# A fused transformer block on eight cores: the input loads repacked into wider rows

## The chip, the cores and the metric

The kernel runs on the 8 cores of one Trainium2 chip; each core computes the output of 128 of the 1,024 tokens, and the cores do not talk to each other. The metric is the device time of the slowest core in microseconds. Before the change it is 155.51 us, the median of three runs (154.64 to 155.65).

## The reference

One block with adaptive layer norm. A condition vector `c` gives six vectors of modulation; `c` is passed through SiLU and multiplied by `wmod`:

```
mod = (silu(c) @ wmod).reshape(2, 6, 1, 512)        # sa, ca, ga, sb, cb, gb
h = layernorm(x) * (1 + ca) + sa                    # x: [2, 512, 512]
x = x + ga * attention(h)                           # 32 heads, latent queries and keys, rotary part
h = layernorm(x) * (1 + cb) + sb
x = x + gb * ffn(h)                                 # 512x512 matrix, a bias, a low-rank part
```

A core needs the keys of all 512 tokens of its batch row, but only the queries of its own 128. So it needs all four 128-token tiles of `x` at the start: its own (`x_own`), and the three others (`x_rest`). It also needs two of the six modulation vectors at once: the scale `ca` and the shift `sa`, each a product with a 512x512 slice of `wmod` (`wm_a`).

## The kernel before, in words

There is no scheduler: five engines run lists of instructions written by hand, and semaphores order them. What matters here is the opening, the first 25 us. After it a loop of 32 slots (one per head) runs scores, softmax, transposes and projections, and keeps TensorE busy almost without a gap.

The opening goes as follows.

- **Loads.** SyncE (`sp`, queue q1) issues `small_in` (35 KB, which holds `c`), `x_own` (256 KB), the identity matrix `ident` (64 KB, rows of 512 bytes), four pieces of `wm_a` (256 KB each), `w_l` (640 KB, the latent weights), the other four pieces of `wm_a`, and then the weights of the loop. ScalarE (`act`, queue q10) issues three loads for `x_rest` (L918), 256 KB each.
- **Warming.** TensorE runs 16 matmuls on `ones` into a bank that nobody reads (`keep_warm`, L396), then waits. Such fillers stand at several places.
- **SiLU rows.** VectorE takes the statistics of `x_own` (L667), waits for `ident`, and makes four diagonal tiles of SiLU values (L686). TensorE multiplies `ones` with them (L417), so that each row of a bank holds the whole SiLU vector.
- **Tokens.** The own tile is normalised and transposed (L413), then 12 fillers stand behind the waits for the other tiles and for the first piece of `wm_a`, then the 12 transposes of the other three tiles, then 9 fillers behind the waits for the next pieces of `wm_a`.
- **Modulation.** VectorE reduces each piece of `wm_a` against the SiLU rows (L700): first the scale piece, then the shift piece of a 128-column chunk `c`, for four chunks. ScalarE applies scale and shift to chunk `c` of the transposed tokens (L942), and TensorE multiplies it with `w_l` (L433, L437).
- **Queries and keys.** From the latents the first queries and keys are made (L355, L360, and so on), and the loop starts.

Of the kernel before, what the change touches and what calls it, by code (L numbers as in the profile page):

```python
# [9 lines left out]
B, S, H = 2, 512, 512  # L10
NH = 32
QR, KVR, RD, ND, VD = 192, 64, 64, 128, 128
P = 128
KT = S // P
HC = H // P
# [5 lines left out]
SECTIONS = 6  # L21
SCALING = (ND + RD) ** -0.5
EPS_LN, EPS_RMS = 1e-5, 1e-6
SHIFT_A, SCALE_A, GATE_A, SHIFT_B, SCALE_B, GATE_B = range(SECTIONS)
# [3 lines left out]
KEEP_WARM_EARLY = 3  # L28
# [21 lines left out]
SUMMED_IN = {GATE_A: (2, 3, 4, 5), SHIFT_B: (10, 11, 11, 12), GATE_B: (15, 15, 18, 18), SCALE_B: (23, 26, 30, 31)}  # L50


def build(nc, x, small, w_lat, wq_pack, rope_pack, wv_pack, wo_pack, w_mod, w_mod_a,
          lora_a, lora_b, lora_w, w_ffn, bias, ident_in, rope_k, out):
    fp32 = mybir.dt.float32
    f32r = mybir.dt.float32r
# [5 lines left out]
    with ctx:  # L62
        def sb(name, shape, dt=fp32, where=ctx):
            return where.enter_context(nc.sbuf_tensor(name, shape, dt))

        def sem(name):
            return ctx.enter_context(nc.semaphore(name))
# [3 lines left out]
        x_own = sb("x_own", [P, H])  # L71
# [35 lines left out]
        x_rest = sb("x_rest", [P, KT - 1, H], where=first)  # L107
# [26 lines left out]
        wo_in = sb("wo_in", [P, 2, GH, H])  # L134

        early_mod = ExitStack()
        wm_a = sb("wm_a", [P, 2, HC, H], where=early_mod)
        early_mod.close()
        wo_hi = sb("wo_hi", [P, WO_RING, H], f32r)
        wo_lo = sb("wo_lo", [P, WO_RING, H], f32r)  # L140
# [19 lines left out]
        turn_bank, q_lat_bank, silu_bank = ps[0:4], ps[4], ps[5]  # L160
# [3 lines left out]

        ld_small, ld_ident, ld_lat, ld_rope, ld_bias, ld_lora, ld_ffn, stored = (
            sem(n) for n in ("ld_small", "ld_ident", "ld_lat", "ld_rope", "ld_bias", "ld_lora", "ld_ffn", "stored"))
        ld_x = [sem(f"ld_x{t}") for t in range(KT)]
        ld_mod = [[sem(f"ld_mod{s}_{k}") for k in range(HC)] for s in range(SECTIONS)]
        ld_wq, ld_rw, ld_wvo = ([sem(f"{n}{g}") for g in range(G)] for n in ("ld_wq", "ld_rw", "ld_wvo"))

# [43 lines left out]
        def tokens(t):  # L214
            return x_own[:, :] if t == 0 else x_rest[:, t - 1, :]
# [55 lines left out]
        def wait_count(eng, semaphore, count):  # L271
            if count > 0:
                eng.wait_ge(semaphore, count)

        @block.sync
        def _(sp):
            def load_wq(g):
                if g >= RAW_WQ:

                    sp.wait_ge(absorbed, g - RAW_WQ + 1)  # L280
                    sp.wait_ge(rope_lo_ready, 2 * (g - RAW_WQ + 1))
                sp.dma_start(rope_in[:, g % RAW_WQ], rope_pack[g]).then_inc(ld_rw[g], 16)
                sp.dma_start(wq_in[:, g % RAW_WQ], wq_pack[g]).then_inc(ld_wq[g], 16)

            def load_wo(g):
                if g >= 2:

                    sp.wait_ge(v_done, g - 1)
                    sp.wait_ge(wo_lo_ready, GH * (g - 1))
                sp.dma_start(wv_in[:, g % 2], wv_pack[g]).then_inc(ld_wvo[g], 16)  # L290
                sp.dma_start(wo_in[:, g % 2], wo_pack[g]).then_inc(ld_wvo[g], 16)

            def load_mod(section, sections_before):

                wait_count(sp, mod_summed, sections_before)
                for k in range(HC):
                    sp.dma_start(wm[:, k, :], w_mod[section, :, k, :]).then_inc(ld_mod[section][k], 16)

            sp.dma_start(small_in[:, :], small).then_inc(ld_small, 16)
            sp.dma_start(x_own[:, :], x[0:P, :]).then_inc(ld_x[0], 16)  # L300
            sp.dma_start(ident[:, :], ident_in).then_inc(ld_ident, 16)
            for c in range(HC):
                for place, section in enumerate((SCALE_A, SHIFT_A)):
                    sp.dma_start(wm_a[:, place, c, :], w_mod_a[place, c]).then_inc(ld_mod[section][c], 16)
                if c == 1:
                    sp.dma_start(w_l[:, :, :], w_lat).then_inc(ld_lat, 16)
            load_wq(0)
            sp.dma_start(ropek[:, :, :, :], rope_k).then_inc(ld_rope, 16)
            for g in range(1, 4):
                load_wq(g)  # L310
            load_mod(GATE_A, 0)
            load_wq(4)
            load_wq(5)
            load_wo(0)
            load_wo(1)
            for g in range(6, G):
                load_wq(g)
            for g in range(2, G):

                if g <= 4:  # L320
                    load_mod((SHIFT_B, GATE_B, SCALE_B)[g - 2], g - 1)
                load_wo(g)
                if g == 5:
                    sp.dma_start(bias_b[:, :], bias.partition_broadcast(P)).then_inc(ld_bias, 16)
                    sp.dma_start(lora_a_sb[:, :, :], lora_a).then_inc(ld_lora, 16)
                    sp.dma_start(lora_b_sb[:, :], lora_b).then_inc(ld_lora, 16)
                    sp.dma_start(lora_w_sb[:, :], lora_w).then_inc(ld_lora, 16)
                    sp.dma_start(w_ffn_sb[:, :, :], w_ffn).then_inc(ld_ffn, 16)
            for k, cols in enumerate(PIECES):
                sp.wait_ge(y_ready, k + 1)  # L330
                sp.dma_start(out[:, cols], y[:, cols]).then_inc(stored, 16)
            sp.wait_ge(stored, 16 * len(PIECES))

        @block.tensor
        def _(pe):
# [50 lines left out]
            def turn_query(g, half=0):  # L386
                count, heads, _, bank = query_part(g, half)
                pe.wait_ge(q_roped, count)
                for h in range(heads.start, heads.stop):
                    last = turn(bank[:, h * P:(h + 1) * P], qs[:, h, :], ident[:, :])  # L390
                last.then_inc(qt_done, 1)

            def keep_warm(count, bank=o_bank):

                for _ in range(count):
                    mm(bank[:, 0:P], ones[:, :], ones[:, :], start=True, stop=True)  # L396
# [13 lines left out]
            def turn_tokens(t):  # L410
                pe.wait_ge(xn_act if t < 2 else xn_dve, t + 1 if t < 2 else t - 1)
                for c in range(HC):
                    last = turn(turn_bank[c][:, t * P:(t + 1) * P], xn[:, t, c * P:(c + 1) * P], ident[:, :])  # L413
                last.then_inc(turned, 1)
# [1 line left out]
            pe.wait_ge(diag_ready, HC)  # L416
            mm(silu_bank[:, :], ones[:, :], h_t[:, 0, :], start=True, stop=True).then_inc(silu_rows, 1)  # L417
            turn_tokens(0)
            for t in range(1, KT):
                pe.wait_ge(ld_x[t], 16)  # L420
                keep_warm(KEEP_WARM_EARLY)
            pe.wait_ge(ld_mod[SCALE_A][0], 16)
            keep_warm(KEEP_WARM_EARLY)
            for t in range(1, KT):
                turn_tokens(t)
            for section, c in ((SHIFT_A, 0), (SCALE_A, 1), (SHIFT_A, 1)):
                pe.wait_ge(ld_mod[section][c], 16)
                keep_warm(KEEP_WARM_EARLY)

            pe.wait_ge(ld_lat, 16)  # L430
            for c in range(HC):
# [205 lines left out]
        def _(dve):  # L637
            v = nc.vector
            chain = [0]

            def link(ins):

                chain[0] += 1
                ins.then_inc(dve_step, 1)
                dve.wait_ge(dve_step, chain[0])
# [16 lines left out]
            def norm_tokens(n):  # L662

                tiles = (range(1), range(1, KT))[n]
                for t in tiles:
                    dve.wait_ge(ld_x[t], 16)
                    last = v.bn_stats(stats[:, t, :], tokens(t))  # L667
                link(last)
                for t in tiles:
                    last = v.bn_aggr(mv[:, t, :], stats[:, t, :])  # L670
                last.then_inc(var_ready, 1)
# [23 lines left out]
                                ALU.subtract, ALU.mult).then_inc(xn_dve, 1)  # L695
            dve.wait_ge(silu_rows, 1)
            for c in range(HC):
                for place, section in enumerate((SCALE_A, SHIFT_A)):
                    dve.wait_ge(ld_mod[section][c], 16)
                    v.tensor_tensor_reduce(wm_a[:, place, c, :], wm_a[:, place, c, :], silu_bank[:, :], 1.0, (1.0, 0.0)[place],  # L700
                                           ALU.mult, ALU.add, accum_out=mod_col[:, place, c:c + 1]).then_inc(mod_ready, 1)

            def absorbed_low(g):
# [25 lines left out]
            def query_low(g, half=0):  # L729
                count, _, cols, bank = query_part(g, half)  # L730
                dve.wait_ge(q_hi_ready, count)
                v.tensor_tensor(q_lo[:, g % 2, cols], bank[:, cols], q_hi[:, g % 2, cols].bitcast(fp32),
                                ALU.subtract).then_inc(q_lo_ready, 1)
# [34 lines left out]
            def keys_low(k):  # L768
                _, keys, _ = key_half(k)
                dve.wait_ge(kt_hi_ready, k + 1)  # L770
                v.tensor_tensor(kt_lo[:, keys], kt_bank[k][:, 0:2 * P], kt_hi[:, keys].bitcast(fp32),
                                ALU.subtract).then_inc(kt_lo_ready, 1)
# [141 lines left out]
        @block.scalar  # L914
        def _(act):
            a = nc.scalar
            for t in range(1, KT):
                a.dma_start(x_rest[:, t - 1, :], x[t * P:(t + 1) * P, :]).then_inc(ld_x[t], 16)  # L918
            act.wait_ge(ld_small, 16)
            a.activation(e_col[:, :], c_in[:, :], ACT.Exp, scale=-1.0).then_inc(e_ready, 1)  # L920
            def deviations(n):
# [350 lines left out]
```

## Time and profile before

| what | us |
|---|---|
| median of three runs | 155.51 |
| the profiled execution's own time | 154.15 |
| its span on the slowest core (core 5) | 152.4 |
| spans of the other cores | 150.3 to 151.6 |
| TensorE busy on core 5 | 142.6 (94%) |
| VectorE busy | 121.1 (79%) |
| ScalarE busy | 98.5 (65%) |
| GpSimd busy | 83.5 (55%) |

The profiled execution is 1.36 us shorter than the median of the runs, and 1.75 us of its 154.15 lie outside the span. The page shows core 5, the slowest; the other cores can be asked for one by one, and that matters here, since core 5 is not like the others in its opening. Times below are from the start of a core's span.

### The profile page before, as it was taken

How to read it: one execution, taken by the hardware profiler on the slowest of the kernel's cores; microseconds unless marked ns; L12 is line 12 of the kernel's file. 1: busy time of each engine (PE TensorE's matmuls, PEld its weight loads, DVE VectorE, ACT ScalarE, POOL GpSimd, SP SyncE). 2: the span in 40 equal slices, each digit the busy share in tenths (PEclk: the TensorE clock that was granted, in tenths of full speed). 3: DMA queues.
4: the chain of work that ended last, by engine and by line, in shares of the span. 5: the costliest groups of instructions: out<-in, count | busy, mean ns of one | idle time of the engine just before them, and what ended most of it. 6: DMA issues, size and time to landing. Idle time of an engine off the chain costs nothing.

```text
span 152.4 us, 2687 instructions; the slowest of 8 cores (150.3 to 152.4 us)
## 1 busy us (share of the span) xinstructions
PE 142.6 (94%) x889; PEld 121.7 (80%) x889; DVE 121.1 (79%) x270; ACT 98.5 (65%) x219; POOL 83.5 (55%) x90
## 2 busy tenths in 40 slices
PE   7869999799898898999899999999999999999993
PEld 7739998688787677888788887888888876889892
DVE  0299706956999989999999899899799899669723
ACT  3332517479595699787778676878796869772300
POOL 1000056916873877747775766867766887554300
PEclk9968999999999999999999999999999999999999
DMA  3899993793499895080866005964978607100002
GB/s 106 222 311 302 320 342 95 215 307 158 137 317 303 306 318 209 0 344 0 169 199 260 0 0 131 239 256 136 245 287 249 261 0 282 62 0 4 0 0 69
DMA packets 10381, 27.27 MB, mean 179 GB/s; under 512 B 1408, under 2 KB 2048, under 8 KB 9216
## 3 DMA queue, kind: packets, MB, share of 16 engines
q1 hardware_dynamic: 9936, 26.32, 53.7%
q10 hardware_dynamic: 432, 0.79, 1.7%
q8 instruction: 7, 0.11, 0.3%
q14 instruction: 6, 0.05, 0.1%
HBM read 26.84 MB, written 0.26 MB: 178 GB/s over the span
## 4 chain that ended last, share of the span: by engine, by line
PE 70%; DVE 18%; DMA 4%; issue 3%; ACT 2%; SPq 0%
PE ps L501 9%; PE ps L487 7%; PE ps L515 5%; PE ps L471 4%; PE ps L477 4%; PE ps L474 4%; DMA x_own<-in_x 4%; PE ps L396 4%; PE ps L530 4%; PE ps L532 3%; PE ps L531 3%; PE ps L355 3%; DVE mod_sum L660 3%; PE ps L437 2%; PE ps L630 2%
## 5 line engine op out<-in xcount | busy, mean ns | idle before, releaser
L1175 POOL TENSOR_TENSOR wo_lo<-wo_in,wo_hi 128x512 fp32r<-128x512 f32 x29 | 37.7, 1302 | 12.1 <-ACT wo_hi L1025 12.1
L1183 POOL TENSOR_TENSOR probs<-probs,row_rec 128x512 f32<-128x512 f32 x25 | 26.0, 1040 | 21.9 <-DVE row_rec L814 21.5
L1063 ACT ACTIVATE probs<-ps,neg_max 128x512 f32<-128x512 f32 x32 | 22.0, 688 | 11.0 <-DVE neg_max L846 10.3
L846 DVE TENSOR_REDUCE neg_max<-ps 128x1 f32<-128x512 f32 x32 | 21.7, 678 | 2.7 <-PE ps L477 2.7
L823 DVE TENSOR_TENSOR pt_lo<-ps,pt_hi 128x512 fp32r<-128x512 f32 x32 | 21.8, 685 | 1.9 <-ACT pt_hi L1045 1.7
L1045 ACT ACTIVATE pt_hi<-ps 128x512 fp32r<-128x512 f32 x32 | 19.1, 597 | 6.5 <-PE ps L487 6.0
L1025 ACT ACTIVATE wo_hi<-wo_in 128x512 fp32r<-128x512 f32 x32 | 19.9, 629 | 1.1 <-DMA wo_in<-in_wo_pack 1.1
L487 PEld LDWEIGHTS ps<-ident,probs 128*128 128x128 f32 x128 | 15.9, 140 | 4.8 <-DVE probs L817 0.7
L487 PE MATMUL ps<-ident,probs 128*128 128x128 f32 x128 | 19.2, 272 | 0.3 <-DVE pt_lo L823 0.3
L396 PE MATMUL ps<-ones 128*128 128x128 f32 x98 | 14.8, 313 | 1.0 <-POOL eps_ln L1121 1.0
L396 PEld LDWEIGHTS ps<-ones 128*128 128x128 f32 x98 | 14.0, 227 | 1.0 <-POOL eps_ln L1121 1.0
L660 DVE SCALAR_TENSOR_TENSOR mod_sum<-wm,s_col,mod_sum 128x512 f32<-128x512 f32 x12 | 14.0, 1169 | 0.3
L471 PE MATMUL ps<-kt_hi,q_hi 128*128 128x512 f32 x32 | 14.2, 444 | 0.0
L530 PE MATMUL ps<-wo_hi,v_lo 128*128 128x512 f32 x28 | 12.3, 438 | 1.0 <-issue 1.0
L474 PE MATMUL ps<-kt_hi,q_lo 128*128 128x512 f32 x32 | 12.6, 395 | 0.0
L477 PE MATMUL ps<-kt_lo,q_hi 128*128 128x512 f32 x32 | 12.6, 393 | 0.0
L1151 POOL CAST wh<-rope_in 128x512 fp32r<-128x512 f32 x2 | 1.2, 610 | 18.0 <-DMA rope_in<-in_rope_pack 18.0
L532 PE MATMUL ps<-wo_hi,v_hi 128*128 128x512 f32 x28 | 11.0, 394 | 0.0
L531 PE MATMUL ps<-wo_lo,v_hi 128*128 128x512 f32 x28 | 11.0, 392 | 0.0
L501 PE MATMUL ps<-pt_lo,kc 128*128 128x512 f32 x32 | 9.3, 413 | 0.6 <-DVE pt_lo L823 0.6
L501 PE MATMUL ps<-pt_hi,kc 128*128 128x512 f32 x32 | 9.0, 403 | 0.0
L355 PEld LDWEIGHTS ps<-wq_in 128*128 128x128 f32 x64 | 8.1, 191 | 1.1 <-DVE wh L711 0.8
(160 smaller groups left out, 313.1 us busy)
## 6 DMA issues: line engine op xcount, KB each, us to landing
wo_in<-in_wo_pack SPq DMA_DIRECT2D x8, 1024.0 KB, 8.8
wq_in<-in_wq_pack SPq DMA_DIRECT2D x8, 512.0 KB, 11.4
wm<-in_w_mod SPq DMA_DIRECT2D x16, 256.0 KB, 6.1
wm_a<-in_w_mod_a SPq DMA_DIRECT2D x8, 256.0 KB, 9.7
rope_in<-in_rope_pack SPq DMA_DIRECT2D x8, 256.0 KB, 10.5
wv_in<-in_wv_pack SPq DMA_DIRECT2D x8, 256.0 KB, 4.5
w_ffn_sb<-in_w_ffn SPq DMA_DIRECT2D x1, 1024.0 KB, 11.2
x_rest<-in_x ACTq DMA_DIRECT2D x3, 256.0 KB, 6.2
```

The lines of the kernel that those rows point to most:

```text
L396: mm(bank[:, 0:P], ones[:, :], ones[:, :], start=True, stop=True)
L471: mm(bank[:, :], q_hi[:, g % 2, cols], kt_hi[:, :], start=True, stop=False)
L474: mm(bank[:, :], q_lo[:, g % 2, cols], kt_hi[:, :], start=False, stop=False)
L487: last = turn(t_bank[i % 2][:, j * P:(j + 1) * P], probs[:, i % PROBS, j * P:(j + 1) * P], ident[:, :])
L501: last = mm(pv_bank[:, :], kc[:, j, :], part[:, g % 2, j].rearrange("p h q -> p (h q)"), start=(part is pt_hi and j == 0), stop=(part is p ...
L823: v.tensor_tensor(pt_lo[:, g % 2, :, h, :], t_bank[i % 2][:, :].rearrange("p (j q) -> p j q", q=P), pt_hi[:, g % 2, :, h, :].bitcast(fp32) ...
L846: v.reduce_max(neg_max[:, i % PROBS:i % PROBS + 1], s_bank[i % 2][:, :], AX_X, negate=True).then_inc(max_ready, 1)
L1025: a.activation(wo_hi[:, m % WO_RING, :], wo_in[:, m // GH % 2, m % GH, :], ACT.Copy).then_inc(wo_hi_ready, 1)
L1045: a.activation(pt_hi[:, g % 2, :, h, :], t_bank[i % 2][:, :].rearrange("p (j q) -> p j q", q=P), ACT.Copy).then_inc(t_hi_ready, 1)
L1063: a.activation(probs[:, i % PROBS, :], s_bank[i % 2][:, :], ACT.Exp, bias=neg_max[:, i % PROBS:i % PROBS + 1], accum_out=row_sum[:, i % PR ...
L1175: gp.tensor_tensor(wo_lo[:, m % WO_RING, :], wo_in[:, m // GH % 2, m % GH, :], wo_hi[:, m % WO_RING, :].bitcast(fp32), ALU.subtract).then_ ...
L1183: gp.tensor_tensor(probs[:, n % PROBS, :], probs[:, n % PROBS, :], row_rec[:, n % PROBS:n % PROBS + 1].broadcast_to((P, S)), ALU.mult).the ...
```

## The change

Two loads are repacked on the host, and the code that issues and awaits them follows.

- The three loads of the other tiles (128 rows of 2 KB each) become one load of 128 rows of 6 KB, with one semaphore.
- The scale piece and the shift piece of a chunk (each 128 rows of 2 KB) become one load of 128 rows of 4 KB. Eight loads become four. VectorE waits once per chunk, for both pieces.
- TensorE's fillers in the opening: 12 stay 12 ahead of the transposes of the other tiles, and 9 become 6 after them.

```diff
-        ld_x = [sem(f"ld_x{t}") for t in range(KT)]
+        ld_own, ld_others, ld_mod_a = sem("ld_own"), sem("ld_others"), [sem(f"ld_mod_a{c}") for c in range(HC)]
...
-            sp.dma_start(x_own[:, :], x[0:P, :]).then_inc(ld_x[0], 16)
+            sp.dma_start(x_own[:, :], x).then_inc(ld_own, 16)
             sp.dma_start(ident[:, :], ident_in).then_inc(ld_ident, 16)
             for c in range(HC):
-                for place, section in enumerate((SCALE_A, SHIFT_A)):
-                    sp.dma_start(wm_a[:, place, c, :], w_mod_a[place, c]).then_inc(ld_mod[section][c], 16)
+                sp.dma_start(wm_a[:, c], w_mod_a[c]).then_inc(ld_mod_a[c], 16)
...
             turn_tokens(0)
-            for t in range(1, KT):
-                pe.wait_ge(ld_x[t], 16)
-                keep_warm(KEEP_WARM_EARLY)
-            pe.wait_ge(ld_mod[SCALE_A][0], 16)
+            pe.wait_ge(ld_others, 16)
+            keep_warm(3 * KEEP_WARM_EARLY)
+            pe.wait_ge(ld_mod_a[0], 16)
             keep_warm(KEEP_WARM_EARLY)
             for t in range(1, KT):
                 turn_tokens(t)
-            for section, c in ((SHIFT_A, 0), (SCALE_A, 1), (SHIFT_A, 1)):
-                pe.wait_ge(ld_mod[section][c], 16)
-                keep_warm(KEEP_WARM_EARLY)
+            pe.wait_ge(ld_mod_a[1], 16)
+            keep_warm(2 * KEEP_WARM_EARLY)
...
             for c in range(HC):
-                for place, section in enumerate((SCALE_A, SHIFT_A)):
-                    dve.wait_ge(ld_mod[section][c], 16)
-                    v.tensor_tensor_reduce(wm_a[:, place, c, :], wm_a[:, place, c, :], silu_bank[:, :], 1.0, (1.0, 0.0)[place],
+                dve.wait_ge(ld_mod_a[c], 16)
+                for place in range(2):
+                    v.tensor_tensor_reduce(wm_a[:, c, place, :], wm_a[:, c, place, :], silu_bank[:, :], 1.0, (1.0, 0.0)[place],
...
-            for t in range(1, KT):
-                a.dma_start(x_rest[:, t - 1, :], x[t * P:(t + 1) * P, :]).then_inc(ld_x[t], 16)
+            a.dma_start(x_rest[:, :, :], x_others).then_inc(ld_others, 16)
```

TensorE's list in the opening, from the warming fillers on. `ones` marks a filler, `ident,xn` a transpose of tokens, `w_l,h_t` the latents. Before:

```order
L396 MATMUL ps<-ones 128x128 x16
L417 MATMUL ps<-h_t,ones 128x512
L413 MATMUL ps<-ident,xn 128x128 x4
L396 MATMUL ps<-ones 128x128 x12
L413 MATMUL ps<-ident,xn 128x128 x12
L396 MATMUL ps<-ones 128x128 x9
L433 MATMUL ps<-w_l,h_t 128x192
```

and now:

```order
L395 MATMUL ps<-ones 128x128 x16
L416 MATMUL ps<-h_t,ones 128x512
L412 MATMUL ps<-ident,xn 128x128 x4
L395 MATMUL ps<-ones 128x128 x12
L412 MATMUL ps<-ident,xn 128x128 x12
L395 MATMUL ps<-ones 128x128 x6
L430 MATMUL ps<-w_l,h_t 128x192
```

Three fillers ahead of the first latent matmul are gone; nothing else on TensorE moved.

SyncE's list of loads at the start. Before:

```order
L299 DMA small_in<-in_small 128x70
L300 DMA x_own<-in_x 128x512
L301 DMA ident<-in_ident_in 128x128
L304 DMA wm_a<-in_w_mod_a 128x512 x4
L306 DMA w_l<-in_w_lat 128x1280
L304 DMA wm_a<-in_w_mod_a 128x512 x4
```

and now:

```order
L299 DMA small_in<-in_small 128x70
L300 DMA x_own<-in_x 128x512
L301 DMA ident<-in_ident_in 128x128
L303 DMA wm_a<-in_w_mod_a 128x1024 x2
L305 DMA w_l<-in_w_lat 128x1280
L303 DMA wm_a<-in_w_mod_a 128x1024 x2
```

The order and the bytes are the same; four issues fewer stand in the list, and ScalarE's list has one load where it had three.

## Rows read from the trace of the kernel before

**Rows 1.** Spans and granted clocks of two cores: us, mean granted TensorE clock.

```profile
core 5: 152.4 us, clock 0.989
...
core 7: 150.9 us, clock 1.000
```

**Rows 2.** The page, packets of all loads and stores by their size.

```profile
DMA packets 10381, 27.27 MB, mean 179 GB/s; under 512 B 1408, under 2 KB 2048, under 8 KB 9216
```

**Rows 3.** Chain of waits, core 5, opening: start us, us, what.

```profile
1.15 6.03 DMA x_own<-in_x
...
16.18 2.01 PE ps L396 x18
```

**Rows 4.** DMA queues, core 7, 2.5 to 3.5 us: packets, MB, share of 16 engines.

```profile
q10 hardware_dynamic: 128, 0.25, 63.5%
q1 hardware_dynamic: 133, 0.06, 29.3%
```

**Rows 5.** Loads by line, core 7: duration ns, start us; below it, issue to landing.

```profile
L300 SPq DMA_DIRECT2D x_own<-in_x x1: 418/418/418, 1.2 to 1.2; - x1
...
DMA to landing us min/median/max: 5.8/5.8/5.8
...
L301 SPq DMA_DIRECT2D ident<-in_ident_in x1: 422/422/422, 1.6 to 1.6; - x1
...
DMA to landing us min/median/max: 6.2/6.2/6.2
```

**Rows 6.** Stretches of core 7: busy us of each engine, clock, DMA share, GB/s.

```profile
2.00:4.00 2.00, 2.00 (x11) 2.00 (x11) 0.00 (x0) 1.44 (x2) 0.00 (x0) 1.00 0.79 227
4.00:6.00 2.00, 2.00 (x11) 2.00 (x11) 0.51 (x3) 1.33 (x2) 0.00 (x0) 1.00 0.66 145
6.00:8.00 2.00, 1.21 (x11) 1.01 (x9) 0.92 (x3) 0.07 (x1) 0.00 (x0) 1.00 1.04 287
```

**Rows 7.** DMA packets of core 7 in 13.8:15.8, then in 17.3:18.

```profile
DMA packets 342, 0.62 MB, mean 310 GB/s; under 512 B 39, under 2 KB 39, under 8 KB 342
...
DMA packets 83, 0.28 MB, mean 398 GB/s; under 512 B 7, under 2 KB 7, under 8 KB 83
```

**Rows 8.** Timeline of core 7: start us, us, what [idle before <-releaser].

```profile
6.98 0.70 DVE L667 BATCH_NORM_STATS2 stats<-x_own 128x6 f32<-128x512 f32 x1 [2.24 <-DMA x_own<-in_x]
...
7.96 0.87 DVE L686 TENSOR_SCALAR h_t<-ident,s_col 128x128 f32<-128x128 f32 x4
...
8.98 1.10 PE L417 MATMUL ps<-h_t,ones 128*128 128x512 f32 x2 [1.77 <-DVE h_t L686]
...
14.69 1.64 ACT L942 ACTIVATE h_t<-ps,mod_col 128x512 f32<-128x512 f32 x2 [1.80 <-PE ps L413]
...
16.49 0.49 PE L433 MATMUL ps<-w_l,h_t 128*128 128x192 f32 x2
...
18.06 0.69 DVE L700 CUSTOM_DVE_ANT_0 wm_a<-wm_a,ps 128x512 f32<-128x512 f32 x1
...
18.80 0.78 ACT L942 ACTIVATE h_t<-ps,mod_col 128x512 f32<-128x512 f32 x1 [1.26 <-DVE mod_col L700]
...
20.59 0.49 PE L433 MATMUL ps<-w_l,h_t 128*128 128x192 f32 x2
```

**Rows 9.** Timelines of cores 5, 3, 5 and 7, in this order.

```profile
9.04 2.04 PE L417 MATMUL ps<-h_t,ones 128*128 128x512 f32 x2 [2.07 <-DVE h_t L686]
...
8.81 1.10 PE L417 MATMUL ps<-h_t,ones 128*128 128x512 f32 x2 [2.24 <-DVE h_t L686]
...
24.50 0.68 PE L360 MATMUL ps<-wq_in 128*64 128x64 f32 x8
...
22.96 0.68 PE L360 MATMUL ps<-wq_in 128*64 128x64 f32 x8
```

**Rows 10.** Stretches of core 5: busy us of each engine, clock, DMA share, GB/s.

```profile
8.00:10.00 2.00, 0.96 (x1) 0.50 (x2) 1.97 (x9) 1.10 (x2) 0.00 (x0) 0.73 0.98 289
10.00:12.00 2.00, 2.00 (x8) 1.32 (x7) 1.50 (x7) 0.30 (x2) 0.00 (x0) 0.50 1.01 305
```

More of the change, by code:

```diff
@@ L50, with build @@
 SUMMED_IN = {GATE_A: (2, 3, 4, 5), SHIFT_B: (10, 11, 11, 12), GATE_B: (15, 15, 18, 18), SCALE_B: (23, 26, 30, 31)}
-def build(nc, x, small, w_lat, wq_pack, rope_pack, wv_pack, wo_pack, w_mod, w_mod_a,
+def build(nc, x, x_others, small, w_lat, wq_pack, rope_pack, wv_pack, wo_pack, w_mod, w_mod_a,
           lora_a, lora_b, lora_w, w_ffn, bias, ident_in, rope_k, out):
@@ L136, in build @@
         early_mod = ExitStack()
-        wm_a = sb("wm_a", [P, 2, HC, H], where=early_mod)
+        wm_a = sb("wm_a", [P, HC, 2, H], where=early_mod)
         early_mod.close()
@@ L665, in norm_tokens @@
                 for t in tiles:
-                    dve.wait_ge(ld_x[t], 16)
+                    dve.wait_ge(*((ld_others, 16) if n else (ld_own, 16)))
                     last = v.bn_stats(stats[:, t, :], tokens(t))
@@ L1240 @@
         "w_mod": a["wmod"].reshape(HC, P, SECTIONS, H).transpose(2, 1, 0, 3),
-        "w_mod_a": a["wmod"].reshape(H, SECTIONS, H)[:, [SCALE_A, SHIFT_A]].transpose(1, 2, 0).reshape(2, HC, P, H),
+        "w_mod_a": a["wmod"].reshape(H, SECTIONS, H)[:, [SCALE_A, SHIFT_A]].transpose(2, 1, 0).reshape(HC, P, 2, H),
         "lora_a": by_partition(a["ffn_lora_A"].reshape(P, H).T),
@@ L1248 @@
     }
-    names = ["x", "small", "w_lat", "wq_pack", "rope_pack", "wv_pack", "wo_pack", "w_mod", "w_mod_a",
+    names = ["x", "x_others", "small", "w_lat", "wq_pack", "rope_pack", "wv_pack", "wo_pack", "w_mod", "w_mod_a",
              "lora_a", "lora_b", "lora_w", "w_ffn", "bias", "ident_in", "rope_k"]
@@ L1258 @@
         each = {
-            "x": tiles[b, order].reshape(S, H),
+            "x": tiles[b, own],
+            "x_others": tiles[b, order[1:]].swapaxes(0, 1),
             "small": np.concatenate([a["c"][b].reshape(HC, P).T, gains], 1),
```

## The prediction, made before the changed kernel ran

> **What bounds the kernel now.** The first view is the one of the cores, since the metric is the slowest of them. Core 5 sets the span at 152.4 us with a granted clock of 0.989; core 7 is the plain case, 150.9 us at 1.000 [rows 1]. The second view is the chain of waits in the opening, the only part that the change touches. On core 5 it begins with 6.03 us of waiting for `x_own`, and later holds 2.01 us of fillers, 9 matmuls that the profile counts as 18 passes [rows 3]. From the landing of `x_own` on, the chain runs on TensorE nearly without a break: the landing at 6.98 starts the statistics, these and `ident` the diagonal tiles at 7.96, these the SiLU matmul L417 at 8.98 [rows 8]. So the opening is bound by when `x_own` lands and by what TensorE does after it, fillers included.
>
> Does a shift in the opening reach the end? The matmul L360 starts at 24.50 on core 5 and at 22.96 on core 7 [rows 9], 1.54 us apart; their spans are 1.5 us apart [rows 1]. Yes, one for one. The loop behind the opening gives nothing back.
>
> The sum below is made against the profiled execution, 154.15 us with a span of 152.4; the median of the runs, 155.51, lies 1.36 above it, and I carry the difference over to the median.
>
> **The fillers: -0.67 us.** Nine fillers become six between the last transposes of tokens and the first latent matmul. 2.01 us for 18 passes [rows 3] makes 0.112 us a pass, so the 6 passes of three fillers are 0.67 us. Is TensorE then held by something else? On core 7 the first latent matmul, at 16.49, moves to 15.82. It needs chunk 0 of the tokens: ScalarE makes the first two chunks in 1.64 us from 14.69 [rows 8], the first therefore by some 15.5. The last chunk is ready at 18.80 + 0.78 = 19.58 and is used at 20.59, or 19.92 after the cut [rows 8]. Both are in time, with 0.3 us to spare, so I take the whole 0.67. The 12 fillers ahead of the transposes stay 12; they now wait for one load in place of three, which has long landed in either case.
>
> **The load of the other tiles: +0.37 us.** It is 768 KB on ScalarE's queue, q10, and its issue starts as early as that of the first of the three did. `x_own` is on q1. How do the two queues share the engines? In 2.5 to 3.5 us q10 moved 128 packets with 0.25 MB, nearly the whole of its first load (0.26 MB), with 63.5% of the engines' time; q1 had 133 packets with 0.06 MB [rows 4]. 133 packets of so few bytes are nearly all the 280-byte rows of `small_in`. So `x_own` hardly moved before the first load of q10 was through, although it was issued 0.4 us after it. The queues take turns by whole loads, or nearly.
>
> The Trainium skill has this as a rule (DMA: Bandwidth & Descriptors, in Queues, rings and completion order): an engine goes round its queue rows packet by packet, and a packet holds some 9 to 17 descriptors, where a load here gives an engine 8 rows. By it all of `x_rest` goes ahead of `x_own`, which is the reading taken here; the rule speaks against this change, and the rows agree with it.
>
> Until now one turn of q10 was 256 KB, and `x_own` went ahead of the second and third load or beside them. Now the turn is 768 KB, and `x_own` ends behind 35 + 768 + 256 = 1,059 KB, 1,084 kB. Core 7 moved 227 GB/s in 2 to 4 us, 145 in 4 to 6 and 287 in 6 to 8 [rows 6]: 454 + 290 = 744 kB by 6.0, and the other 340 at 287 take 1.18 us, so 7.18. Wider rows go faster: with rows of 2 KB the queue moved 310 GB/s, in a stretch of the 4 KB rows of `wq_in` 398 [rows 7]. That would take a fifth off the 2.5 us that 786 kB need at 310; as the stretch of 145 GB/s shows that something else slows these loads too, I take 0.4 us off: 6.8. Then comes the time from the last row to the semaphore. I estimate 0.5 us: `small_in`'s rows end before 3.5 us with the window of rows 4, and `x_own` itself lands 5.8 us after an issue at 1.15 [rows 5]. So 7.35, against 6.98, which makes **+0.37**. The bounds: 0, if `x_own` keeps its place; +1.8, if another 256 KB of waiting goes at 145 GB/s. The value is near the low end since the stretch at 145 is already in the sum.
>
> `ident` is behind `x_own` in the queue. It lands at 1.62 + 6.2 = 7.8 now [rows 5], and the bytes ahead of it do not change in number (all of `x`); at 7.6 or so it is in time for the diagonal tiles, which move from 7.96 to 8.33.
>
> **Pieces of `wm_a` by pairs: nothing.** VectorE may start a chunk only when both pieces are in. On core 7 it starts the last shift piece at 18.06 [rows 8], the moment at which that piece lands; the scale piece before it (0.69 us) would now start there. The last chunk would be ready up to 0.69 us later, at 20.27, and TensorE needs it at 20.59 - 0.67 + 0.37 = 20.29. Just covered; and the rows of 4 KB should land earlier, since 2 MB go at more than 310 GB/s. If that cover were gone, the cost is 0.4 us at most (20.27 against 19.92).
>
> **Fewer issues: nothing.** SyncE issues four loads less, some 0.4 us each [rows 5], and ScalarE two less. The last of these pieces is issued around 7 us and lands at 18: the engines' queues are full and the issue is not what they wait for. ScalarE's next work waits for `small_in`. Rows of 6 KB are not cut up: 10,381 - 9,216 = 1,165 packets are of 8 KB or more [rows 2], which are the nine loads with rows of 8 KB, 128 packets each, and 13 others.
>
> **The sum:** -0.67 + 0.37 = -0.30, thus 153.85 for the profiled execution and **155.2** for the median. With the bounds of 0 and +0.9 on the delay this case spans 154.8 to 155.7.
>
> **Rival B, the wide rows win.** The turn of q10 does not hold `x_own` back, or the rate makes up for it and more. For it: 398 GB/s against 310 [rows 7], and a gap of 145 GB/s which may be due to many small loads at once. Against it: rows 4. With `x_own` in its old place the gain is the fillers alone, 154.8; with the opening's loads a fifth faster on the 3 us between 4 and 7, `x_own` lands another 0.6 earlier: 154.3. The Trainium skill's advice in DMA: Bandwidth & Descriptors, Rules for kernel authors, to merge many small transfers into one large one, is this case; by the fit on that page (2.0 us and bytes at 436 GB/s), 1,084 kB are there 4.5 us after the issue, at 5.6, and the time would be 153.5, which no row here bears out.
>
> **Rival C, the clock; slower.** TensorE idles ahead of L417: 1.77 us on core 7, and its clock stays; 2.07 us on core 5, and the clock is granted at 0.73 and 0.50 in the next stretches of 2 us [rows 9, 10]: the lower of its two levels, 1.2 GHz. L417 takes 2.04 us in place of 1.10 [rows 8, 9]. The price is the 1.54 us of L360, less the 0.06 by which core 5 started later: 1.48 us. But core 3 idled 2.24 us and kept its clock [rows 9]. A later `x_own` makes the idle time 2.14 on core 7 and 2.44 on core 5, so more cores fall. It decides if the runs that make the median had no fallen core until now: then 155.2 + 1.5 = 156.7. Against it: the profiled execution has one already, and is the shortest of all. If the runs had one too, little is added.
>
> **Rival D, the load is held up more.** The +1.8 above in place of +0.37: 155.5 - 0.67 + 1.8 = 156.6, or the last chunk late by 0.4 as well. It is the same mechanism as in the forecast, at its price's upper end.
>
> **The numbers.** Forecast 0.50, B 0.20, C 0.20, D 0.10. The range of 8 in 10 leaves out the low part of B and the high part of C: 154.2 to 156.9. About 1%, 1.55 us, is what a measurement can tell here. Faster by more (below 153.95) is half of B at most: 0.09. Slower by more (above 157.07) is the upper part of C and D: 0.14. The rest, 0.77, is within 1%.
>
> **What would show it.** In the changed profile: three fillers less (12 passes in place of 18) between the transposes and the first latent matmul, in about 1.4 us. The statistics of `x_own` at 7.0 to 7.7 on core 7 in place of 6.98. In the queues, q10 with its one load done before q1 has moved more than `small_in`. The diagonal tiles right behind the statistics, not behind `ident`. No wait of ScalarE's last chunk that TensorE feels. L360 earlier by 0.3 us where the clock is full. The forecast is wrong if `x_own` lands before 6.9, if a core's clock falls where none did, or if L360 and the span move by different amounts.

## The result and the profile after

The changed kernel is **slower**: 156.33 us, the median of 13 runs (156.02 to 157.45), against 155.65 of 13 runs of the kernel before beside it. The ratio is 1.0075, with a 95% interval of 1.005 to 1.010. Forecast was a gain of 0.30 us. Now and then an execution of any version takes several per cent longer, as one of the 13 before did with 170.2 us; the ratios leave such executions out. The profiled execution took 156.85 us, with a span of 155.1 on core 7.

The view of the cores comes first, as before [rows 1]: span, mean granted clock.

```profile
core 0: 151.5 us, clock 0.998
...
core 4: 151.4 us, clock 1.000
core 5: 154.2 us, clock 0.987
core 6: 151.7 us, clock 1.000
core 7: 155.1 us, clock 0.978
```

Before, two of eight cores lay below 0.99: core 5, which lost its clock in the opening, and core 0 (0.987), which lost it at 140 us. Now five do, all of them in the opening, and core 7, which was at 1.000 and 150.9 us, is the slowest core and 4.2 us longer than it was. In the page the packets of the loads are fewer, 9,517 in place of 10,381 [rows 2], for the same bytes.

The chain of waits on core 7 (start us, us, what) names the places [rows 3]:

```profile
1.16 7.13 DMA x_own<-in_x
10.15 2.05 PE ps L416 x2
13.05 4.13 PE ps L395 x24
...
119.45 1.62 DVE probs L814
```

`x_own` now takes 7.13 us of the chain, and the 12 fillers take 4.13 us. The queues of core 7 in 4 to 5 us show why `x_own` is late (packets, MB, share of 16 engines). First before:

```profile
q10 hardware_dynamic: 48, 0.10, 70.2%
q1 hardware_dynamic: 34, 0.06, 21.1%
```

and after:

```profile
q10 hardware_dynamic: 36, 0.22, 150.2%
q1 hardware_dynamic: 9, 0.00, 1.0%
```

The wide load has the engines to itself, and q1, which carries `x_own`, moves 9 small packets. This is what the working read from rows 4, one load longer. The Trainium skill's account of how an engine goes round its queue rows packet by packet (DMA: Bandwidth & Descriptors, Queues, rings and completion order) is the same picture, and this row agrees: 36 packets of q10 beside 9 small ones of q1. The prediction quotes 9 to 17 descriptors for one turn; in e9 below a turn was longer. Its load gives an engine 24 rows, and on core 3 q10 moved 334 of its 384 rows in 2 to 5 us while q1 moved 58 packets with 0.02 MB.

Now the timeline of core 7 (start us, us, what [idle before <-releaser]), against rows 8 and 9:

```profile
8.32 0.69 DVE L664 BATCH_NORM_STATS2 stats<-x_own 128x6 f32<-128x512 f32 x1 [2.55 <-DMA x_own<-in_x]
...
10.15 2.05 PE L416 MATMUL ps<-h_t,ones 128*128 128x512 f32 x2 [3.08 <-DVE h_t L683]
...
12.84 4.34 PE L395 MATMUL ps<-ones 128*128 128x128 f32 x24
...
19.67 0.49 PE L430 MATMUL ps<-w_l,h_t 128*128 128x192 f32 x2
...
26.14 0.68 PE L359 MATMUL ps<-wq_in 128*64 128x64 f32 x8
```

and its stretches (us, busy of PE, PEld, DVE, ACT and POOL, clock, DMA share, GB/s), against rows 6:

```profile
2.00:4.00 2.00, 2.00 (x11) 2.00 (x11) 0.00 (x0) 0.45 (x1) 0.00 (x0) 1.00 0.71 167
4.00:6.00 2.00, 2.00 (x12) 2.00 (x12) 0.51 (x3) 1.11 (x2) 0.00 (x0) 1.00 1.02 191
6.00:8.00 2.00, 1.07 (x10) 0.88 (x8) 0.00 (x0) 0.38 (x1) 0.00 (x0) 1.00 0.97 309
8.00:10.00 2.00, 0.00 (x0) 0.00 (x0) 1.65 (x7) 0.29 (x1) 0.00 (x0) 0.79 1.04 320
10.00:12.00 2.00, 1.85 (x3) 0.72 (x4) 1.97 (x6) 0.81 (x1) 0.00 (x0) 0.50 0.91 272
12.00:14.00 2.00, 2.00 (x11) 2.00 (x10) 1.46 (x8) 1.05 (x2) 0.00 (x0) 0.50 1.01 322
14.00:16.00 2.00, 2.00 (x11) 2.00 (x11) 2.00 (x8) 0.06 (x1) 0.00 (x0) 0.51 1.03 309
```

**The account of core 7**, up to the start of the queries. They started at 22.96 [rows 9] and start at 26.14, 3.18 us later:

- The SiLU matmul starts 1.17 us later (10.15 against 8.98), because the statistics of `x_own` start 1.34 us later (8.32 against 6.98).
- From there to the first latent matmul it is 9.52 us (19.67 - 10.15) against 7.51. Six filler passes less should have made it 7.51 - 0.67 = 6.84; the other 2.68 are the clock. It lies at half its level, 1.2 GHz, through three stretches; in them stand the SiLU matmul with 2.05 us in place of 1.10, and 24 filler passes in 4.34.
- From the first latent matmul to the queries nothing changes: 6.47 us in both.

1.17 + 2.68 - 0.67 = 3.18. The span of core 7 grew by 4.2. The other 1.0 us is behind the opening, in the row `probs L814` of the chain, to which the last section comes back.

Core 0 kept its clock, and shows the fillers' part alone:

```profile
8.96 1.10 PE L416 MATMUL ps<-h_t,ones 128*128 128x512 f32 x2 [2.59 <-DVE h_t L683]
...
15.80 0.49 PE L430 MATMUL ps<-w_l,h_t 128*128 128x192 f32 x2
...
18.82 0.30 PEld L430 LDWEIGHTS ps<-w_l,h_t 128*128 128x128 f32 x2 [0.16 <-ACT h_t L938]
```

15.80 - 8.96 = 6.84 us: the 0.67 is there to the hundredth. The wait of 0.16 us, here on the weight load of the third chunk's latents, comes from the paired pieces of `wm_a`. With what follows from it the queries start at 22.51 on this core, 6.71 us after the first latent matmul in place of 6.47, so the pairs cost 0.24 us here; on the other seven cores it is 6.47 or 6.48.

### The profile page after: what moved, and what is told of

It is laid out like the page before. It is cut to its first block, busy times and chain, and to the rows that moved or that the text cites. A ratio compares the mean times of both kernels' runs of the same rounds, so it can differ in the third digit from the quotient of the medians.

```text
span 155.1 us, 2669 instructions; the slowest of 8 cores (151.4 to 155.1 us)
## 1 busy us (share of the span) xinstructions
PE 143.4 (92%) x883; PEld 122.2 (79%) x883; DVE 122.3 (79%) x270; ACT 98.4 (63%) x219; POOL 83.2 (54%) x90
## 2 busy tenths in 40 slices
DMA packets 9517, 27.27 MB, mean 176 GB/s; under 512 B 1312, under 2 KB 1952, under 8 KB 8352
## 4 chain that ended last, share of the span: by engine, by line
PE 60%; DVE 25%; issue 5%; DMA 5%; ACT 3%; SPq 0%; ACTq 0%
PE ps L498 7%; PE ps L484 5%; DMA x_own<-in_x 5%; PE ps L395 4%; DVE mod_sum L657 4%; PE ps L512 4%; PE ps L468 3%; DVE neg_max L843 3%; PE ps L474 3%; PE ps L471 3%; DVE pt_lo L820 3%; PE ps L527 3%; PE ps L354 3%; PE ps L529 3%; PE ps L528 3%
## 5 line engine op out<-in xcount | busy, mean ns | idle before, releaser
L395 PE MATMUL ps<-ones 128*128 128x128 f32 x92 | 15.5, 336 | 1.0 <-POOL eps_ln L1117 1.0
L395 PEld LDWEIGHTS ps<-ones 128*128 128x128 f32 x92 | 14.7, 249 | 1.0 <-POOL eps_ln L1117 1.0
## 6 DMA issues: line engine op xcount, KB each, us to landing
rope_in<-in_rope_pack SPq DMA_DIRECT2D x8, 256.0 KB, 10.9
```

## Experiments

Theory: `x_own` waits behind the whole of q10's load, so 768 KB in place of 256 KB hold it back; the longer idle time then costs cores their clock. Rivals: the pairs of `wm_a`; the rows of 6 KB as such, whatever the size of a load; a clock that falls for another reason. Each kernel was timed beside the kernel before on its own chip, whose median is in the table. "Lowered" is the share of core spans, over all its compared runs, with a mean clock below 0.9965. The last two columns count, in each version's one trace, the cores whose clock was at its lower level in the opening (8 to 16 us) and late (140 to 146 us). In the trace of the kernel before these are 1 and 1, in that of the changed kernel 5 and 0.

| kernel | us | before | ratio (95%) | lowered | opening | late |
|---|---|---|---|---|---|---|
| e1_x_only | 155.68 | 153.99 | 1.0124 (1.0077 to 1.0171) | 53% | 5 | 0 |
| e2_mod_only | 153.69 | 153.99 | 1.0007 (0.9979 to 1.0035) | 20% | 0 | 2 |
| e3_own_first | 153.65 | 153.99 | 0.9982 (0.9949 to 1.0015) | 15% | 0 | 1 |
| e4_warm24 | 155.64 | 153.99 | 1.0117 (1.0073 to 1.0162) | 33% | 2 | 1 |
| e5_split | 156.18 | 154.29 | 1.0117 (1.0082 to 1.0152) | 84% | 7 | 1 |
| e6_fill6 | 153.78 | 154.29 | 0.9959 (0.9927 to 0.9991) | 20% | 0 | 2 |
| e7_warm32 | 154.78 | 154.29 | 1.0024 (0.9999 to 1.0049) | 8% | 0 | 1 |
| e8_again | 156.12 | 154.29 | 1.0111 (1.0055 to 1.0167) | 53% | 4 | 2 |
| e9_narrow | 156.49 | 154.06 | 1.0170 (1.0133 to 1.0206) | 65% | 6 | 1 |
| e10_best | 153.82 | 154.06 | 0.9978 (0.9948 to 1.0008) | 14% | 0 | 2 |
| e11_best_late | 153.04 | 154.06 | 0.9947 (0.9920 to 0.9973) | 0% | 0 | 0 |
| e12_before_warm32 | 155.92 | 154.06 | 1.0137 (1.0107 to 1.0167) | 23% | 0 | 3 |

The change itself has 68% in its 13 first runs; the kernel before has 10 to 19% on these three chips.

**One half of the change at a time.** e1_x_only merges the loads of the tiles and leaves `wm_a` and the nine fillers.

```diff
+            a.dma_start(x_rest[:, :, :], x_others).then_inc(ld_others, 16)
...
+            pe.wait_ge(ld_others, 16)
+            keep_warm(3 * KEEP_WARM_EARLY)
```

> Only the load of the other tiles is merged (one load of 6 KB rows on ScalarE's queue); the pieces of wm_a, their waits and the 9 fillers stay as before. Theory Q (x_own is held back by the whole 768 KB of the other queue, and TensorE's clock falls in the longer idle time): x_own lands 1.2 us later on cores 1, 3, 5 and 7, as in the changed kernel, the clock is below 1.000 on most cores, and the time is that of the changed kernel plus the three fillers, 156.3 + 0.7 = 157.0, 1.3 us over the kernel before. Rival P (the loss sits in the paired pieces of wm_a or in the fewer fillers): within 0.3 us of the kernel before.

e2_mod_only is the other half, the pairs of `wm_a` with six fillers.

```diff
+                sp.dma_start(wm_a[:, c], w_mod_a[c]).then_inc(ld_mod_a[c], 16)
...
+            pe.wait_ge(ld_mod_a[1], 16)
+            keep_warm(2 * KEEP_WARM_EARLY)
```

> Only the pieces of wm_a are paired, with 6 fillers in place of 9; the loads of x stay as before. Theory Q: the three fillers are a plain gain of 0.67 us and the pairs cost nothing, so the kernel before less 0.7, 155.0, and as many cores with a fallen clock as before. Rival P: slower than before by up to the 1.2 us that the changed kernel lost.

The loss is all in e1: 1.0124 against 1.0007. Of the two with three fillers less, the one with the pairs (e2) is 0.7 us slower by the ratios than the one without (e6), but their intervals overlap, and by the median of all core spans the gap is 0.2 us (150.40 against 150.70 before for e2, 150.40 against 150.90 for e6). In e2's trace VectorE waits up to 1.1 us for a pair, and the queries start 6.47 us after the first latent matmul on six of eight cores, 6.64 and 6.82 on the other two. So the trace shows a price of up to 0.35 us on a core.

**Place of `x_own`.** e3_own_first is the changed kernel with `x_own` ahead of the wide load, on the same queue.

```diff
-            sp.dma_start(x_own[:, :], x).then_inc(ld_own, 16)
...
+            a.dma_start(x_own[:, :], x).then_inc(ld_own, 16)
             a.dma_start(x_rest[:, :, :], x_others).then_inc(ld_others, 16)
```

> The changed kernel with x_own moved from SyncE's queue to the front of ScalarE's, ahead of the one load of the other tiles; ident follows small_in on SyncE's. Theory Q: x_own lands at about 4.1 us, as the first 256 KB of that queue did before, TensorE is at the SiLU matmul right behind its 16 warming fillers (6 to 7.5 us) with no idle time, the clock holds, and the opening is then bound by the last pieces of wm_a, which land at 17 to 18 us: 1 to 2 us under the kernel before, 153.7 to 154.7. Rival P: the place of x_own matters little, within 0.3 us of the changed kernel.

Core 7 of e3, timeline:

```profile
4.40 0.69 DVE L663 BATCH_NORM_STATS2 stats<-x_own 128x6 f32<-128x512 f32 x1
...
6.83 1.02 PE L415 MATMUL ps<-h_t,ones 128*128 128x512 f32 x2
...
8.61 1.88 DVE L663 BATCH_NORM_STATS2 stats<-x_rest 128x6 f32<-128x512 f32 x3 [2.27 <-DMA x_rest<-in_x_others]
...
12.55 1.53 PE L411 MATMUL ps<-ident,xn 128*128 128x128 f32 x12 [0.97 <-ACT xn L926]
```

`x_own` starts its statistics 3.9 us earlier than in the change, TensorE does not idle ahead of the SiLU matmul here (on cores 2 and 6 it still does, for 1.91 and 1.47 us), and no core's clock falls in the opening. The loss of 1% is gone, with the wide load still there. But the SiLU matmul, 2.15 us earlier than in rows 8, brings no more at the end than the three fillers did (e3 at 0.998, e6 below at 0.996): the limit moves on. On this core VectorE now waits 2.27 us for the other tiles, and TensorE 0.97 us for the normalised tiles ahead of the transposes; seven of eight cores have such a wait, of 0.59 to 0.97 us. On cores 0 and 1 TensorE also waits 0.53 and 1.31 us for a chunk behind a pair of `wm_a`.

**The clock.** e4_warm24 and e7_warm32 are the changed kernel with longer warm-ups, e8_again is the changed kernel unaltered, on the chip of e7.

```diff
-WARM_UP = 16
+WARM_UP = 24          # e4; 32 in e7 and in e12
```

> The changed kernel with 24 warming fillers in place of 16. On cores 1, 3, 5 and 7 the SiLU matmul starts at 10.1 to 10.6 us after 2.9 to 3.8 us of idle time; 8 more fillers at full clock take 1.8 us of these. If the fallen clock is a part of the loss of its own (it falls in the idle time): the granted clock is 1.000 on most cores at the same landing of x_own, and the time falls by some 1.2 us, to 155.1. If the late load alone makes the loss: within 0.3 us of the changed kernel, and slower on cores where the fillers outlast the wait.

> The changed kernel with 32 warming fillers in place of 16 (24 left up to 2.6 us of idle time on the latest cores and the clock fell on a third of them). If the idle time makes the clock fall: no core falls in the opening, at the price of TensorE arriving up to 0.8 us late on the cores where x_own is early; the median of all cores' spans falls by 1.2 us against the changed kernel, and the time by 1 us or more, since no core of 1.5 us more is left to set it. If not: the clock falls as often as with 24, and the time is that of the changed kernel or above.

> The changed kernel once more, to stand on the same chip beside the next three. Both theories: 0.5 to 1.2% slower than the kernel before, and about two thirds of all cores with a granted clock below 0.997, as in its first timing.

With 24, fewer cores fall, but those that do still set the time. With 32 no core's clock falls in the opening, and the time drops by 1.34 us against e8, although TensorE starts the SiLU matmul no earlier: at 9.6 to 11.2 us in e7's trace, at 9.0 to 10.2 in e8's. So the clock is a cost of its own, beside the later landing. In e8 the spans at full clock have a median of 150.5 us, those lowered once 152.8, those more 153.95; before, on the same chip, 150.7 and 152.3. In this pair the cores at full clock lose nothing, fillers and later load together. That does not make the later load free: these cores are not a random choice, and in the first 13 runs of the changed kernel such spans have a median of 151.5. What grew for certain is the number of fallen cores and how long they are down, in one fall or two: in those 13 runs 22 of 104 spans have a mean clock of 0.978 or less, in the runs of the kernel before on the three chips none of 552. The metric takes the slowest of eight. e12_before_warm32 is the control: the same edit on the kernel before.

> The kernel before with 32 warm-up matmuls in place of 16, nothing else. It is the control to e7_warm32, where the same edit took 1.34 us off the changed kernel. Theory one: the longer warm-up helps by keeping the clock while x_own is late, and the kernel before seldom loses its clock in the opening: then it gains nothing here, 0.998 to 1.002, or up to 0.003 more where warm-ups still run when x_own has landed. Theory two: more warm-up is worth something in itself, whatever the load does: then 0.991 to 0.995, and the figure of e7_warm32 says nothing on the later load.

The expectation of no effect was wrong: it loses 1.4%. In both kernels TensorE now starts the SiLU matmul only when the warm-ups are through. Core 7 of e12,

```profile
6.57 0.69 DVE L667 BATCH_NORM_STATS2 stats<-x_own 128x6 f32<-128x512 f32 x1 [2.25 <-DMA x_own<-in_x]
...
11.10 1.02 PE L417 MATMUL ps<-h_t,ones 128*128 128x512 f32 x2
```

and core 3 of e7:

```profile
8.11 0.69 DVE L664 BATCH_NORM_STATS2 stats<-x_own 128x6 f32<-128x512 f32 x1 [0.88 <-DMA x_own<-in_x]
...
11.15 1.02 PE L416 MATMUL ps<-h_t,ones 128*128 128x512 f32 x2
```

`x_own` is in 1.5 us earlier in the one and TensorE takes it at the same moment. 32 warm-ups are too many for the kernel before, where the data is there; for the changed one they fill a wait. So e7's 1.34 us understates what the fallen clocks cost, since it carries a price of its own. With the landing hidden in both, the changed kernel is 1.1% faster than the one before (1.0024 / 1.0137). The medians of all core spans, each against before on its chip, give +1.05 and +1.50, so 0.45 us of that is on every core, for which the three fillers (0.67 us) are the likely reason; the rest is put down to the late falls, of which e12 has more (3 of 8 cores in its trace against 1, 23% of all spans against 8%). No run isolates that last part.

**Size of the load or width of its rows.** e5_split keeps rows of 6 KB and loads them in three loads by partitions; e9_narrow keeps one load and takes rows of 2 KB.

```diff
+            for lo, hi in ((0, 48), (48, 96), (96, P)):           # e5
+                a.dma_start(x_rest[lo:hi, :, :], x_others[lo:hi]).then_inc(ld_others, 16)
...
+            a.dma_start(x_rest[:, :, :], x_others.transpose([1, 0, 2]))   # e9
```

> The changed kernel with the load of the other tiles cut into three by partitions (48, 48 and 32 rows of 6 KB): the rows stay wide, the loads are 288, 288 and 192 KB. If the queues take turns by whole loads (theory Q): x_own goes behind the first 288 KB only and lands as in the kernel before, at 6 to 7 us; the clock holds on over 80% of the cores; the time is that of the kernel before or 0.3 us under it. If the width of the rows is what holds x_own back (rival W: the engines take turns by rows, and a row of 6 KB is three times as long): x_own lands at 7.3 to 8.4 us as in the changed kernel, and the time is within 0.3 us of it.

> The changed kernel, its load of the other tiles still one load of 768 KB on ScalarE's queue, but out of rows of 2 KB as before (384 packets in place of 128). With e5_split (rows of 6 KB, three loads) it makes a square: one load or three, wide rows or narrow. Theory one: what holds x_own back is that one turn of the queue now carries all three tiles, whatever their rows are. Then x_own lands as late as in the change (8.2 to 8.5 us on cores 1, 3, 5, 7; its rows start only at 5 to 6 us), the clock falls on half or more of the cores, and the ratio is 1.008 to 1.012. Theory two: it is the 6 KB rows that hold x_own's rows back, row for row. Then x_own lands as in the kernel before (6.1 to 7.2), hardly a core's clock falls, and the ratio is 0.996 to 1.000, since three fillers less are still in.

Neither brings the old time back, so neither reading holds alone. The queues of core 3 in 4 to 5 us, first of the kernel before:

```profile
q10 hardware_dynamic: 41, 0.08, 51.6%
q1 hardware_dynamic: 31, 0.05, 38.3%
```

e5, then e9:

```profile
q10 hardware_dynamic: 31, 0.18, 75.1%
q1 hardware_dynamic: 36, 0.07, 30.9%
```

```profile
q10 hardware_dynamic: 111, 0.22, 108.8%
q1 hardware_dynamic: 3, 0.01, 1.6%
```

One load of 768 KB shuts q1 out, with narrow rows too (e9): this part is the size. In three loads (e5) q1 has its share again, and `x_own` still lands 6.0 to 7.2 us after its issue, as in the changed kernel (6.0 to 7.3), where it was 4.9 to 6.0 before. There q10 moved three times the bytes per packet beside it. That the wide rows then take their time from `x_own` row by row fits, but no run isolates it; it stays open.

**What is left when the load is as it was.** e6_fill6 is the kernel before with six fillers in place of the nine after the transposes of the tokens, nothing else.

```diff
-                keep_warm(KEEP_WARM_EARLY)
+                keep_warm(KEEP_WARM_EARLY - 1)
```

> The kernel before with 6 fillers in place of 9 ahead of the first latent matmul, all loads as before. Theory Q: 0.67 us less in the opening on each core (the matmul L360 at 21.6 to 22.3 us at full clock), and 0.2 to 0.7 us less in time, as the pairs cost nothing. If the pairs cost what the fillers gave (the run with the pairs alone was no faster): clearly faster than that run, 0.7 us under the kernel before.

It is faster: 0.9959 (0.9927 to 0.9991), 0.6 us, which fits the filler term of 0.67 arriving at the end.

**Towards a better version.** e10_best adds `x_own` first on ScalarE's queue to e6; e11_best_late adds six late filler passes to e10.

```diff
-            sp.dma_start(x_own[:, :], x[0:P, :]).then_inc(ld_x[0], 16)
...
+            a.dma_start(x_own[:, :], x[0:P, :]).then_inc(ld_x[0], 16)      # act, ahead of the others
...
-KEEP_WARM_LATE = 5
+KEEP_WARM_LATE = 8                                                      # e11 only
```

> The kernel before, with three fillers less (six in place of nine) and with x_own issued first on ScalarE's queue, the three tiles of 256 KB behind it. Nothing is merged. Theory one (x_own's place in the queues is what counts): x_own lands 3.2 to 4.0 us after its issue, the SiLU matmul starts at 7 to 8 us in place of 9 and TensorE hardly idles ahead of it; no core's clock falls in the opening; the tiles land soon enough, by 9 us. TensorE then meets the next limit, the last piece of wm_a at 17 to 18 us, so that only part of the 1.5 us reaches the main loop: it starts at 21.3 to 22.2 us, and the ratio is 0.990 to 0.996. Rival: the opening is bound by the pieces of wm_a already, as it was in e3_own_first, whose ratio was 0.998: then this is no better than e6_fill6, 0.996, or worse by what the other tiles lose.

> As e10_best, with eight late fillers in place of five, just ahead of the transposes of the output part, at about 140 us. Theory: the core that is the slowest in most runs is one whose clock falls at 141 to 144 us, where TensorE has waited; six passes more keep it busy through that wait. Then no core shows the lower clock in that stretch, the output part takes 27.3 us on all of them in place of 28.7 on one or two, and the ratio is 0.5 to 1.4 us below that of e10_best. Rival: the fall is owed to the stretches behind it, where TensorE has work of one column or waits for VectorE, and the fillers change nothing, or cost up to 0.3 us where they end later than what TensorE waited for.

e10 is no better than e6 (0.9978 and 0.9959, intervals overlap). That is the rival's number, but not for its reason. Core 7 of the kernel before, then two rows of core 7 of e10:

```profile
9.02 1.87 DVE L667 BATCH_NORM_STATS2 stats<-x_rest 128x6 f32<-128x512 f32 x3
```

```profile
10.22 0.69 DVE L666 BATCH_NORM_STATS2 stats<-x_rest 128x6 f32<-128x512 f32 x1 [1.14 <-DMA x_rest<-in_x]
...
12.97 1.53 PE L412 MATMUL ps<-ident,xn 128*128 128x128 f32 x12 [1.12 <-ACT xn L930]
```

With `x_own` ahead, VectorE waits for the third of the other tiles, and the statistics of these tiles end at 10.91 us, as they did before (10.89). TensorE waits 1.1 us for the normalised tiles, on all eight cores, and from the first latent matmul to the queries it needs 6.47 us on every core, with no wait for `wm_a`. So the next bound behind `x_own` is the landing of the other tiles. e11 gains 0.78 us more on the same chip, and is the fastest of all, 0.9947 (0.992 to 0.997). Where from? Core 6 of e10, timeline and stretches:

```profile
139.46 1.36 PE L395 MATMUL ps<-ones 128*128 128x128 f32 x10
141.17 1.01 PE L615 MATMUL ps<-ident,xn 128*128 128x128 f32 x4 [0.35 <-DVE xn L898]
...
142.83 1.92 PE L622 MATMUL ps<-h,lora_a_sb 128*128 128x128 f32 x8
```

```profile
142.00:144.00 2.00, 2.00 (x11) 2.00 (x11) 0.52 (x2) 0.81 (x2) 0.85 (x1) 0.50 0.00 0
```

and core 6 of e11:

```profile
139.81 2.03 PE L395 MATMUL ps<-ones 128*128 128x128 f32 x16
141.68 0.60 PE L615 MATMUL ps<-ident,xn 128*128 128x128 f32 x4
...
142.66 1.16 PE L622 MATMUL ps<-h,lora_a_sb 128*128 128x128 f32 x8
```

```profile
142.00:144.00 2.00, 2.00 (x17) 1.88 (x16) 0.73 (x2) 0.95 (x3) 1.18 (x1) 1.00 0.00 0
```

At 141 us TensorE idles 0.35 us, and on some cores the clock then drops to its lower level; L622 takes 1.92 us in place of 1.16. The wait is there on all eight cores of e10, and two of them lose their clock; core 0 of the kernel before lost it at the same place. With the wait filled, no core span of 96 is lowered (14% of 80 in e10). From the start of these fillers to the end of the span a core at full clock takes 10.9 to 11.0 us in e10 and 11.0 to 11.2 in e11, a core that loses its clock there 12.4. So the six passes cost 0.1 to 0.3 us and spare 1.5, and the median of all core spans does not move (150.50 against 150.55): only the slowest core gains.

## Why the prediction was wrong, step by step

- **Fillers, -0.67: right.** 6.84 us from SiLU matmul to first latent on core 0, and 0.6 us of time in e6.
- **Load of the other tiles, +0.37: mechanism right, the size wrong.** The working put `x_own` behind all of q10's load, and rows show that. It measured +1.34 on core 7 (8.32 against 6.98), between the forecast and its upper bound of +1.8, and 0.4 to 1.6 us on the eight cores. Two terms failed. The 0.4 us taken off for wider rows were not there: core 7 moved 167 and 191 GB/s in 2 to 6 us against 227 and 145 [rows 6], 716 kB in place of 744, and 309 against 287 in 6 to 8. The rate of 398 GB/s [rows 7] came from a stretch late in the opening and said nothing of its first microseconds. And the bytes ahead of the landing were counted too low. The queues of core 7 in 6 to 8.3 us:

```profile
q1 hardware_dynamic: 355, 0.62, 84.2%
q10 hardware_dynamic: 31, 0.10, 11.8%
```

  Of q1's 0.62 MB, `x_own` and `ident` are 0.33 at most; the rest is the first pair of `wm_a`, which moves beside them. By 8.3 us some 1.43 MB had moved (716 kB and 0.72 MB), where the working counted 1,084 kB.
- **The clock, rival C: it happened, in addition to the forecast's delay, and for more.** It was priced at 1.48 us for a fallen core and given 0.20 because the profiled execution had a fallen core already. On core 7 the larger delay alone turns the forecast's -0.30 into +0.50 (1.17 - 0.67), and the clock makes it 3.18: these two are the steps that failed. The slip is there: with a later `x_own` on every core, more than one core falls, and the slowest core stays down longer, or falls twice (core 3 of e8): in 10 of the 13 runs its mean clock is 0.976 to 0.978, where a single fall leaves 0.987 to 0.989. Core 7 paid 2.68 us. The right question was how many of eight are near the edge. Rows 9 showed it: idle times of 1.77 to 2.24 us with one fall; now 3.08 us on core 7. The times of C and D, 156.7 and 156.6, both lie near the measured 156.33, so the time alone does not tell them apart; core 7's 2.68 us of clock beside 1.17 us of delay, and e7, do.
- **Pairs of `wm_a`, nothing: nearly.** They cost 0.24 us on core 0 and nothing on the other seven, up to 0.35 us on a core of e2, within the 0.4 us that the working allowed. The ratios of e2 and e6 alone do not exclude 0.7 us or more.
- **Fewer issues, nothing:** no row speaks against it.
- **One for one to the end: not quite.** Core 7's queries moved 3.18 us and its span 4.2. Two events downstream come or stay away with the timing: the tie below, and the late fall.
- **Rival B, the wide rows win: wrong** (e1, e5, e9). The Trainium skill's advice in DMA: Bandwidth & Descriptors, Rules for kernel authors, to merge many small transfers, did not pay here (e1, 1.0124), as a load of 256 KB that work waits for stood behind the merged one. The fit that the prediction quotes put the landing at 5.6 us; it came at 8.3 on core 7. In the Trainium skill (DMA: Bandwidth & Descriptors, Anatomy of one DMA) that fit is for loads issued from GpSimd, which these are not.

## To carry over

Before merging loads, ask which urgent load on another queue will stand behind the large one: put the urgent one first, look at what the others then wait for, and take no rate from another stretch of the trace. Where a stage has an idle wait ahead of TensorE on all cores, count the cores near a clock fall, since the metric takes the slowest of eight. Fillers are worth their place in the wait and cost their length anywhere else: three opening fillers less and six passes at 140 us more, with `x_own` first, made the best version here. `x_own` first added nothing measurable to the kernel before (e10 against e6), and the late passes were not tried without it.

## Not expected of the hardware

The same VectorE operation took 0.48 or 1.62 us. Core 6 of the kernel before, then of the changed one:

```profile
115.52 0.48 DVE L817 TENSOR_SCALAR probs<-probs,row_rec 128x512 f32<-128x512 f32 x1
115.58 1.58 POOL L1175 TENSOR_TENSOR wo_lo<-wo_in,wo_hi 128x512 fp32r<-128x512 f32 x1 [0.71 <-ACT wo_hi L1025]
```

```profile
115.98 1.62 DVE L814 TENSOR_SCALAR probs<-probs,row_rec 128x512 f32<-128x512 f32 x1
116.03 1.29 POOL L1171 TENSOR_TENSOR wo_lo<-wo_in,wo_hi 128x512 fp32r<-128x512 f32 x1 [0.70 <-ACT wo_hi L1021]
```

The two start within 0.06 us of each other in both; one of them is served first, and the other is longer: GpSimd's by 0.3 us, or VectorE's by 1.1, and VectorE's is on the path. On core 7 of the changed kernel the same happens at 119.45 us. There VectorE is 3.12 us later than before at this row (119.45 against 116.33) and 4.27 at its next (121.00 against 116.73), so it makes the 1.0 us left over on core 7. No experiment varied it alone, and it comes and goes: in the trace of the kernel before no core has it, in that of the changed kernel five of eight (0, 4, 5, 6 and 7), and in e8, the same kernel, only core 6, with the same loss of 1.1%. Over all fourteen traces it is 23 of 112 cores. So it lengthens this one profiled execution, full-clock cores 4 and 6 among them (151.4 and 151.7 us, 150.7 and 150.3 before), but it is not what makes the changed kernel slower.
